# Results C11 and C22 kept in PSUM banks instead of SBUF staging, in a block with fast 2x2 matrix products

**Trace summary.** One profiled execution on the slowest core, in us unless ns is written; L12 is line 12 of the kernel. 1 busy time (PEld: TensorE's weight loads), 2 busy tenths in 40 slices (PEclk: granted clock), 3 DMA queues, 4 the chain that ended last, 5 costly groups with the idle time before them and its releaser, 6 DMA issues.

```text
span 3644.9 us, 53488 instructions; the slowest of 8 cores (3616.9 to 3644.9 us)
## 1 busy us (share of the span) xinstructions
PE 3375.8 (93%) x15296; PEld 1510.2 (41%) x15296; DVE 2067.8 (57%) x2639; ACT 1271.6 (35%) x2143; POOL 1963.2 (54%) x1529
## 2 busy tenths in 40 slices
PE   2899898988999999999999999999999899898776
PEld 2344343433444444444444444444444344343332
DVE  6677677777545555445445445564353634645766
ACT  5344445343333333333333333333334222232332
POOL 4647464645544455544455444565555575775443
PEclk9889999999999999999999999999999999999998
DMA  7245556453233233322332322353554767668898
GB/s 243 89 131 156 179 173 185 134 190 133 99 104 101 102 116 105 110 97 97 113 116 99 106 103 99 116 191 133 151 151 126 232 190 221 223 190 262 207 218 232
DMA packets 194680, 549.02 MB, mean 151 GB/s; under 512 B 19552, under 2 KB 114016, under 8 KB 150880
## 3 DMA queue, kind: packets, MB, share of 16 engines
q1 hardware_dynamic: 162880, 490.80, 40.9%
q0 software_dynamic: 9216, 33.56, 5.3%
q10 hardware_dynamic: 22304, 21.26, 2.3%
HBM read 432.29 MB, written 146.80 MB: 159 GB/s over the span
## 4 chain that ended last, share of the span: by engine, by line
PE 72%; DMA 10%; DVE 7%; issue 6%; ACT 2%; POOL 2%; SPq 1%; DVEq 0%; ACTq 0%; POOLq 0%
PE ps L655 69%; DMA out<-f 3%; DMA f<-acc 2%; DMA bset<-y 2%; PE ps_s L604 1%; DVE bset L907 1%; POOL wring L497 1%; PE ps_s L609 1%; DVE stats L1004 1%; DMA wbf<-wd 1%; DMA raw<-wj 1%; DVE re L929 1%; DVE f L941 1%; DMA ctx<-ctxst 1%; DVE stg L1069 1%
## 5 line engine op out<-in xcount | busy, mean ns | idle before, releaser
L655 PE MATMUL ps<-bset,wring 128*128 128x512 bf16 x14336 | 3282.4, 386 | 124.6 <-DVE bset L907 37.6
L497 POOL TENSOR_TENSOR wring<-raw 128x512 bf16<-128x512 f32 x1280 | 1710.4, 1366 | 1189.7 <-PE ps L655 1085.6
L655 PEld LDWEIGHTS ps<-bset,wring 128*128 128x128 bf16 x14336 | 1415.5, 99 | 1889.7 <-issue 323.6
L1056 DVE TENSOR_TENSOR stg<-ps,stg 128x512 f32<-128x512 f32 x256 | 176.8, 691 | 598.8 <-PE ps L655 573.7
L844 ACT COPY stg<-ps 128x512 f32<-128x512 f32 x256 | 149.5, 584 | 957.7 <-PE ps L655 957.7
L799 ACT CAST wring<-raw 128x512 bf16<-128x512 f32 x512 | 289.2, 619 | 180.9 <-DMA raw<-wj 142.8
L1069 DVE TENSOR_TENSOR stg<-ps,stg 128x512 f32<-128x512 f32 x256 | 175.8, 687 | 176.4 <-PE ps L655 173.9
L519 POOL TENSOR_TENSOR f<-f,stg 128x512 f32<-128x512 f32 x96 | 128.3, 1348 | 261.1 <-DVE stg L1094 172.3
L1085 DVE TENSOR_TENSOR stg<-stg,ps 128x512 f32<-128x512 f32 x256 | 175.0, 683 | 163.1 <-PE ps L655 163.0
L1101 DVE TENSOR_TENSOR stg<-ps,stg 128x512 f32<-128x512 f32 x240 | 165.3, 689 | 139.2 <-PE ps L655 138.8
L787 ACT COPY raw<-ps_s 128x512 f32<-128x512 f32 x256 | 148.8, 587 | 263.8 <-PE ps_s L609 245.1
(11 more groups left out here) (70 smaller groups left out, 1448.7 us busy)
## 6 DMA issues: line engine op xcount, KB each, us to landing
raw<-wj SPq DMA_DIRECT2D x192, 1024.0 KB, 5.2
acc<-f SPq DMA_DIRECT2D x48, 1024.0 KB, 6.7
y<-yst SPq DMA_DIRECT2D x256, 128.0 KB, 2.1
wbf<-wd POOLq DMA_DIRECT2D x64, 512.0 KB, 9.6
bset<-y SPq DMA_DIRECT2D x32, 1024.0 KB, 12.5
f<-acc SPq DMA_DIRECT2D x32, 1024.0 KB, 6.2
z<-zhl SPq DMA_DIRECT2D x64, 256.0 KB, 4.0
zin<-z ACTq DMA_DIRECT2D x64, 256.0 KB, 4.2
```

The costliest lines, as they stand in the source:

```text
L497: s_ws.inc(e.tensor_tensor(wring[j % 2][:, w * 1024 + u * 512:w * 1024 + (u + 1) * 512], raw[u][:, a * 512:(a + 1) * 512], raw[u][:, b * 5 ...
L655: ins = e.matmul(bank(n, role)[:], wring[j % 2][:, w * 1024 + k * 128:w * 1024 + (k + 1) * 128], b5d[:, b, h, k, :], start=(first and k == ...
L1056: s_w.inc(e.tensor_tensor(mw[n % 2], bank(n, 1)[:], mw[n % 2], op=ALU.add))
```

**Starting point.**

| what | before |
|---|---|
| device time, median of 2 runs | 3649.8 us (3648.47 to 3651.13) |
| the profiled execution, its own time | 3646.57 us |
| span of its slowest core (core 5) | 3644.9 us |
| spans of all cores | 3616.9 to 3644.9 us |
| mean granted TensorE clock of the cores | 0.970 to 0.979 |
| TensorE busy | 3375.8 us (93%) |
| VectorE busy | 2067.8 us (57%) |
| ScalarE busy | 1271.6 us (35%) |
| GpSimd busy | 1963.2 us (54%) |
| DMA | 549.02 MB, mean 151 GB/s |

**Computes.**

```python
xn = _layernorm(x)
# linear attention, elementwise state
q, k, v = xn @ Wq.T + bq, xn @ Wk.T + bk, xn @ Wv.T + bv
phi_q, phi_k = elu(q) + 1, elu(k) + 1
kv_sum = cumsum(phi_k * v, axis=tokens)
s = (phi_q * kv_sum) * 128 ** -0.5 @ Wo.T + bo
# FFN with Walsh-Hadamard transforms; INTER = 8192
z = fwht(xn * SU_ug) / 64
h = silu(z @ W_gate.T * (Wscale_gate * 64)) * (z @ W_up.T * (Wscale_up * 64))
y = fwht(h * SU_dp) / 64
g = silu(y @ W_down.T * (Wscale_dp * 64))
out = x + s * g
```

**Change tried.** In all quads but the down ones, the additions that give C11 and C22 write into the bank that they read (roles 2 and 3) and no longer into qb and vr; the epilogues on ScalarE and VectorE read the bank. TensorE waits, before steps 0 and 1 of quad n, for the epilogues of C11 and C22 of quad n-2 as well, and VectorE's sums into vr and qb wait for those additions instead of those epilogues. In the down quads nothing moves (there `wait_done` gives no wait for 11 and 22).

```diff
@@ -637,8 +637,10 @@
                     if s == 0:
                         if n >= 2:
                             e.wait_ge(s_c11.h, n - 1)
+                            wait_done(e, 11, n - 2)
                     elif s == 1 and n >= 2:
                         e.wait_ge(s_c22.h, n - 1)
+                        wait_done(e, 22, n - 2)
                     elif s == 2 and n >= 1:
                         e.wait_ge(s_q.h, n)
                         wait_done(e, 12, n - 1)
@@ -661,7 +663,7 @@
         @blk.scalar
         def _(e):
             def result(n, p):
-                return {11: qb[n % 2], 22: vr[n % 2], 12: bank(n, 0)[:], 21: bank(n, 1)[:]}[p]
+                return bank(n, {12: 0, 21: 1, 11: 2, 22: 3}[p])[:]
 
             def wait_result(n, p):
 
@@ -1063,7 +1065,7 @@
                 if n == 0:
                     wait_xn(e, 15)
                 if n >= 2:
-                    wait_done(e, 22, n - 2)
+                    e.wait_ge(s_c22.h, n - 1)
                     if n - 2 in PACC:
                         e.wait_ge(s_pa.h, 2 * PACC[n - 2] + 2)
                 s_v.inc(e.tensor_tensor(vr[n % 2], bank(n, 2)[:], mw[n % 2], op=ALU.add))
@@ -1076,7 +1078,7 @@
                         sums0_last(1, i)
                 e.wait_ge(s_mm.h, 7 * n + 4)
                 if n >= 2:
-                    wait_done(e, 11, n - 2)
+                    e.wait_ge(s_c11.h, n - 1)
                 s_q.inc(e.tensor_tensor(qb[n % 2], mw[n % 2], bank(n, 0)[:], op=ALU.subtract))
                 final(n - 1, 1)
                 build(n, 3)
@@ -1091,14 +1093,16 @@
                 e.wait_ge(s_q.h, n + 1)
                 if d0 and n - 2 >= 2 * J_D:
                     e.wait_ge(s_pst[n % 2].h, 16 * PREV_STORES[n - 2])
-                s_c11.inc(e.tensor_tensor(prev[n % 2][:, 0:512] if d0 else qb[n % 2], bank(n, 2)[:], qb[n % 2],
+                s_c11.inc(e.tensor_tensor(prev[n % 2][:, 0:512] if d0 else qb[n % 2] if kind(n) == "d" else bank(n, 2)[:],
+                                          bank(n, 2)[:], qb[n % 2],
                                           op=ALU.add))
                 epilogue(n, 21)
                 final(n - 1, 3)
                 build(n, 5)
                 e.wait_ge(s_mm.h, 7 * n + 7)
                 e.wait_ge(s_r.h, n + 1)
-                s_c22.inc(e.tensor_tensor(prev[n % 2][:, 1536:2048] if d0 else vr[n % 2], bank(n, 3)[:], vr[n % 2],
+                s_c22.inc(e.tensor_tensor(prev[n % 2][:, 1536:2048] if d0 else vr[n % 2] if kind(n) == "d" else bank(n, 3)[:],
+                                          bank(n, 3)[:], vr[n % 2],
                                           op=ALU.add))
                 build(n, 6)
             for t in range(4):
```

**Predicted.** In the quads of k, v, q, gate, up and o TensorE's matmuls were taken to bound the kernel. Sum: 3649.8 - 8 (k, v, q) - 4 (gate and up) = 3638 us, range 3623 to 3652 us.

**Effect.** New time over old: 0.9923, so faster.

| what | before | after |
|---|---|---|
| device time, median | 3652.91 us (lowest 3634.54, 10 runs) | 3620.11 us (lowest 3611.97, 11 runs) |
| ratio, after to before | | 0.9923, 95% interval 0.9903 to 0.9943 |
| mean of the eight cores' spans in the profiled execution | 3632.6 us | 3608.5 us |
| VectorE busy, slowest core | 2067.8 us | 1959.2 us |
| GpSimd busy, slowest core | 1963.2 us | 1938.2 us |

The medians hold executions in which one die ran at a lower clock; the ratio leaves them out. Applied to the 3649.8 us of before it gives 3621.7 us: the change gains 28 us, and the interval 21 to 35 us. That is faster, by less than 2%.

What follows compares the result with a forecast made beforehand.

Steps and rivals of the forecast that it cites:

- epilogues from a bank would take about 743 ns: Beside GpSimd, line 954 takes 1484 ns from stg and 743 from a bank, line 941 1041 and 740, line 929 1050 from stg.
- the 95 us saved in the up quads: Line 954: VectorE saves 94.8 us with banks as source, nearly all in a stretch where it is not waited for.
- the term of 4 us: Gate and up stretch, 720 to 2560 us: about 4 of the at most 24.8 us to be had there come back.
- a long epilogue now and then delays the next sum: Reason given for about 4 us in the gate and up stretch: long epilogues occasionally hold up the following sum.
- about 8 of the 21.9 us to come back: k, v, q stretch, 110 to 720 us: about 8 us return of the 21.9 us missing that end with VectorE's M6 sum.
- the two terms named (9.6 and about 10 us): VectorE's savings in lines 941 and 929 with banks as source, 9.6 and about 10 us, where PE does wait for VectorE.
- the new waits of TensorE: PE's waits for the epilogues of two quads earlier should be met a whole quad ahead.
- The feared fall of the clock to 0.92: k, v, q stretch: granted clock falls from 0.94, costing 12 us, PSUM outputs bring nothing: 3662 us; slower by over 2%: 0.01.
- The rest, from the last up product on: The down quads and the tail were forecast to be as before.

**Why the prediction was right in its main mechanism and low in its size.**

The kernel got faster by 28 us (0.9923, interval 0.9903 to 0.9943). The main cause: VectorE's epilogues with two SBUF operands waited for GpSimd at work, and late epilogues delayed the sums that TensorE waits for, mainly in the k, v, q quads. With GpSimd's weight sums there cut to 16 of 512 columns, the same epilogues from SBUF fell from 1050 and 1041 ns to 742 and 768 ns in the kernel before, and the change was then worth 0.5 us in that stretch at a clock of 0.94 and 4.3 at 0.99 (cores of one kernel lie up to 13 us apart there), where it is worth 18 with GpSimd at full width. With VectorE's old waits on the staging tiles put back into the changed kernel the stretch stayed short (732.6 us against 752.4 before, at 0.94), so the freed tiles are not the cause.

Point by point:

- That epilogues from a bank would take about 743 ns was right: the product of the up quads went from 1484 to 743 ns, those of k, v and q from 1041 and 1050 to 743 and 745.
- That the 95 us saved in the up quads would hardly count was right: VectorE saved 97 us between 720 and 2560 us, and gate and up got 4 us shorter, the term of 4 us that was forecast. With the change in the k, v, q quads alone these 4 us were absent (1594.0 us), and with it in the v and up quads alone present (1589.9).
- The reason given for that term, that a long epilogue now and then delays the next sum, was wrong, and its size a lucky guess. For 120 of the 128 quads (52 to 172) TensorE took 1502.2 us before and after, long epilogues or not, and core 0, where no up product took over 1.9 us, gained as much as the rest. Some 3.4 of the 4 us (1.7 on core 5) came in quads 50 and 51, which took 30.5 to 30.7 us before (29.0 on core 5) and 27.3 after, and where VectorE was also adding up TensorE's operands.
- The step that failed in size is "about 8 of the 21.9 us to come back" in the k, v, q quads, where 21.9 us is TensorE's listed wait for the M6 sum (VectorE's sum into vr that the sixth product of a quad needs). The stretch gave 20 us, 18 of them at like clock. That wait did fall by 8.4 us on the slowest core (21.9 to 13.5), but it is not all that the epilogues hold up. Take as lateness what the first matmul of each of the 336 products started later than 0.216 us behind the matmul before it, on the four cores near a clock of 0.94 with all matmuls recorded before and the three after. It fell by 15.8 us, from 109.0 to 93.2: 11.7 at the product that needs the M6 sum, 3.2 at the one that needs the predecessor's sum into qb and its C12 epilogue, 2.0 at the one that needs ScalarE's copy of M1, while the others gave back 1.1.
- Part of that lateness is in no row of waits. A matmul is shown as lasting 379 ns, while sixteen of them in a row span 3.62 us, so they start (3.62 - 0.38) / 15 = 0.216 us apart. A start up to 0.163 us late shows no idle time, and a longer one shows that much less. The rows of waits gave a lower bound and were read as the whole.
- The saving on VectorE in the k, v, q quads was also larger than the two terms named (9.6 and about 10 us): comparing busy times on the slowest cores, line 929 to q's buffer saved 4.2 us, q's multiply into ctxst 54.7 - 50.1 = 4.6, the scans 87.7 - 85.1 = 2.6, in all about 31 us. The multiply and the scans read SBUF in both kernels; that they gained by falling beside GpSimd less is likely, but was not tested.
- That the new waits of TensorE, for the epilogues of two quads earlier, cost next to nothing fits: the two products they stand at were late by 2.8 us in all before and 3.2 after, on the same cores.
- The feared fall of the clock to 0.92 did not come: the first stretch has 0.94 on the slowest core both times. (Its price was put at 12 us; 565.86 us times 0.02 is 11.3.) The 2 us that came on top of 18 are from more cores at the higher clock after, which is no work of the change as far as these runs show.
- The rest, from the last up product on, was forecast unchanged and was, within 1 us. 20 + 4 + 1 = 25 us agree with the 24.1 us of the mean spans; the 3 to 4 us up to the ratio's 28 lie inside its interval and are not explained. The 3621.7 us by the ratio lie just under the 3623 us at which the forecast's range of 3623 to 3652 began, and the gain is more than twice the 12 us forecast.

The Trainium skill, in "SBUF — State Buffer", section "Who interferes with whom", states that a VectorE instruction with two SBUF inputs contends with a GpSimd instruction that reads SBUF, and one with at most one SBUF input outside the two-port modes does not. By that rule the epilogues from a bank should not depend on GpSimd at all. The trace agrees: 743 ns from a bank beside GpSimd at full width, 742 to 768 from SBUF with its sums cut short, 1484 from SBUF beside it.

**What to carry to other kernels.**

A result that VectorE has just added up from a PSUM bank can stay in that bank when its next reader combines it with an SBUF tile and GpSimd is busy: the write cost 9 ns more, the read was up to twice as short. Before counting the saving, find the stretches in which the matmul engine waits for VectorE: here 95 us saved gave 4 us in one stretch, nearly all at its start, where VectorE had other work that TensorE needed, and about 31 us gave 18 in another. And size such a gain from the starts of the matmuls, not from one row of waits, since an overlapped matmul hides small waits and one late instruction delays several steps.

**What the runs showed that was not expected.**

Many of the slow epilogues were not a little late but waited through several GpSimd instructions. On seven cores 7 to 28 of the 128 up products from stg took over 3 us (21 on core 5), on core 0 none; after the change the longest on any core is 752 ns. Core 5 before, timeline:

```profile
1544.78 4.96 POOL L497 TENSOR_TENSOR wring<-raw 128x512 bf16<-128x512 f32 x4
...
1546.24 4.05 DVE L954 SCALAR_TENSOR_TENSOR ut<-stg,cols_s,f 128x512 bf16<-128x512 f32 x1
...
1547.45 3.62 PE L655 MATMUL ps<-bset,wring 128*128 128x512 bf16 x16
...
1550.22 0.68 DVE L1069 TENSOR_TENSOR stg<-ps,stg 128x512 f32<-128x512 f32 x1
...
1551.12 1.24 PE L655 MATMUL ps<-bset,wring 128*128 128x512 bf16 x5
```

GpSimd ran four sums of 1.24 us back to back, and the epilogue ended 0.55 us after the last of them (1544.78 + 4.96 = 1549.74; 1546.24 + 4.05 = 1550.29). GpSimd's sums were not slowed there, and VectorE did not get in between two of them. TensorE had 16 matmuls and a small product to do meanwhile, and this delay of 3.3 us cost it nothing, while behind a v quad a delay of 1 us, with a scan behind it that took 0.70 us longer too, left TensorE idle for 1.31 us.

Elsewhere GpSimd was the one that waited: 16 of its weight sums on core 5 took 3.12 to 3.26 us, and each ran into a scan of VectorE (two SBUF operands) that had started before it. The change leaves these scans, and q's multiply, with both operands in SBUF. Beside GpSimd they take 2660 and 783 ns on the slowest core after; with GpSimd's sums narrow they took 2369 and 708 in the kernel before (core 4). Counted by their busy times, some 14 us of VectorE are left there; what TensorE would gain from them was not tested.

The same page of the Trainium skill, "SBUF — State Buffer", section "SBUF: two separate sides", says that whichever of the two starts first gets the shared pair of ports for the whole instruction, and the other blocks. The trace agrees in that VectorE's instruction waited, but having started inside one of GpSimd's it lost to the two that followed as well (4.05 us).
